# Signed edges without negated copies, and a walk over two key rows in turns

**Profile.** One profiled execution on the slowest core, in us unless ns is written; L12 is line 12 of the kernel. 1 busy time (PEld: TensorE's weight loads), 2 busy tenths in 40 slices (PEclk: granted clock), 3 DMA queues, 4 the chain that ended last, 5 costly groups with the idle time before them and its releaser, 6 DMA issues.

```text
span 616.0 us, 21533 instructions; the slowest of 8 cores (600.7 to 616.0 us)
## 1 busy us (share of the span) xinstructions
PE 515.4 (84%) x9166; PEld 425.8 (69%) x9166; DVE 511.6 (83%) x904; ACT 450.1 (73%) x907; POOL 346.9 (56%) x246
## 2 busy tenths in 40 slices
PE   4799798799778898988998886889777779997992
PEld 3577576567555666665786565788777679997992
DVE  1488789888989999899899983846999999996874
ACT  1387676688788987869977884457976678895694
POOL 0266455676988978889788985622755550000102
PEclk9899999999999999999999988879998998997997
DMA  7543725231223231232321005010130361310013
GB/s 187 136 89 99 161 78 137 60 116 36 70 71 104 75 99 37 72 98 78 104 64 42 3 1 103 3 36 2 31 43 3 37 156 19 38 23 17 4 38 102
DMA packets 32191, 41.13 MB, mean 67 GB/s; under 512 B 2592, under 2 KB 20704, under 8 KB 32096
## 3 DMA queue, kind: packets, MB, share of 16 engines
q1 hardware_dynamic: 31120, 38.97, 26.2%
q10 hardware_dynamic: 976, 0.79, 0.5%
HBM read 29.23 MB, written 4.23 MB: 54 GB/s over the span
## 4 chain that ended last, share of the span: by engine, by line
PE 33%; DVE 25%; ACT 17%; issue 13%; DMA 6%; SPq 3%; POOL 2%; DVEq 0%; ACTq 0%; POOLq 0%
PE ps L851 10%; DVE room L1293 8%; ACT room L936 6%; PE ps L804 6%; DVE room L1348 5%; PE ps L785 5%; PE ps L856 4%; ACT ps L970 4%; DMA room<-room 4%; ACT room L1022 2%; PE ps L686 2%; PE ps L728 2%; PE ps L860 2%; DVE room L1318 2%; DMA adj_in<-a_scratch 2%
## 5 line engine op out<-in xcount | busy, mean ns | idle before, releaser
L532 POOL TENSOR_TENSOR room<-room 128x1024 f16<-128x1024 f32 x112 | 219.5, 1969 | 96.5 <-ACT room L936 91.1
L936 ACT ACTIVATE room<-room,consts 128x1024 f32<-128x1024 f32 x128 | 148.2, 1157 | 66.8 <-DVE room L1293 65.9
L851 PE MATMUL ps<-room 128*128 128x130 bf16 (+3 forms) x2048 | 173.4, 216 | 27.5 <-DVE room L1348 14.5
L804 PEld LDWEIGHTS ps<-room 128*128 128x128 bf16 (+1 forms) x4096 | 139.3, 99 | 62.7 <-issue 43.6
L804 PE MATMUL ps<-room 128*128 128x65 bf16 (+1 forms) x4096 | 146.5, 195 | 32.3 <-DVE room L1318 26.9
L1022 ACT ACTIVATE room<-adj_in,b_step 128x1024 bf16<-128x1024 f32 (+1 forms) x144 | 142.0, 1043 | 40.3 <-DVE room L1348 34.1
L1293 DVE SCALAR_TENSOR_TENSOR room<-ps,clip_hi 128x1024 f32<-128x1024 f32 x128 | 154.8, 1210 | 11.3 <-PE ps L785 10.4
L851 PEld LDWEIGHTS ps<-room 128*128 128x128 bf16 x2048 | 132.4, 100 | 32.6 <-DVE room L1348 16.8
L785 PE MATMUL ps<-room 128*128 128x512 f16 x512 | 133.2, 383 | 10.4 <-DMA room<-room 10.4
L856 PE MATMUL ps<-room,edge 128*128 128x65 bf16 x1376 | 129.2, 197 | 3.1 <-issue 3.1
L1348 DVE TENSOR_TENSOR room<-room,edge 128x1024 bf16<-128x1024 bf16 (+1 forms) x144 | 106.6, 774 | 19.2 <-ACT room L1022 11.0
(11 more groups left out here) (125 smaller groups left out, 521.8 us busy)
## 6 DMA issues: line engine op xcount, KB each, us to landing
adj_in<-adjT SPq DMA_DIRECT2D x32, 512.0 KB, 3.9
room<-room SPq DMA_DIRECT2D x32, 128.0 KB, 2.4
adj_in<-a_scratch SPq DMA_DIRECT2D x8, 512.0 KB, 8.6
room<-room SPq DMA_DIRECT2D x32, 64.0 KB, 2.1
xk<-x SPq DMA_DIRECT2D x4, 512.0 KB, 4.2
x_scratch<-xk SPq DMA_DIRECT2D x4, 512.0 KB, 3.5
xt_wh<-x_scratch SPq DMA_DIRECT2D x1, 2048.0 KB, 10.9
xt_wh<-xT SPq DMA_DIRECT2D x3, 512.0 KB, 6.2
```

What stands on the lines that cost most here:

```text
L532: nc.gpsimd.tensor_tensor(probs_lo[:, k % LOWS, :, :], probs[:, k % PROBS, :, :], probs_hi[:, k % PROBS, :, :], ALU.subtract).then_inc(s_l ...
L804: last = nc.tensor.matmul(ps[:, 4 + k % 2, t * DV:t * DV + width], p[:, slot, j, t * P:t * P + P], v[:, c, h, j, :], start=(j == 0 and t = ...
L851: last = nc.tensor.matmul(o[:, 0:DX if both else DV], g_bufs[:, m % 4, tok], w[:, h, jt, 0:DX if both else DV], start=first, stop=False, s ...
L936: nc.scalar.activation(probs[:, k % PROBS, :, :], probs[:, k % PROBS, :, :], ACT.Exp, scale=0.125, bias=consts[:, 0:1]).then_inc(s_e0, 1)
```

**Starting point.**

| | us |
|---|---|
| Median of 3 runs | 614.71 (610.95 to 616.3) |
| Profiled execution, its own time | 617.75 |
| Its span on the slowest core (core 4) | 616.0 |
| Spans of the 8 cores | 600.7 to 616.0 |
| TensorE matmul busy, of the span | 515.4 (84%) |
| VectorE busy | 511.6 (83%) |
| ScalarE busy | 450.1 (73%) |
| GpSimd busy | 346.9 (56%) |
| VectorE busy from 200 to 300 us (layer 0) | 93.12 of 100 |
| TensorE, VectorE and GpSimd busy from 440 to 480 us (layer 1) | 31.59, 38.88 and 22.93 of 40 |
| The same from 520 to 560 us | 35.92, 37.14 and 0.00 of 40 |

**Task.**

```
# layer 0: attention in chunks of 256 keys, softmax inside each chunk
scores = clip(q @ k.T / 8, -10, 10); scores = where(mask == 0, -10, scores)
x = layernorm(x + layernorm(sum over chunks of softmax(scores) @ v, through Wo, + x))
# layer 1: graph attention
e = s_src[i] + s_dst[j]; e = where(e > 0, e, 0.2 * e); e = where(adj != 0, e, -inf)
x = layernorm(x + elu(softmax(e) @ Wh))
```

**Change tried.** The edges become 0 and -1. The conversion compares with zero and subtracts one, and the clip bound multiplies by -160 where it multiplied by 160. In layer 1 g is a logical AND in place of a minimum, n is g + edge in place of g - edge, and the wide tiles multiply the negative edges with w itself. The copies y, their 20 GpSimd instructions and their semaphore go; TensorE waits for both halves of w. Apart from that, the conversion and the clip bound run through their 2 x 512 elements with the two key rows innermost (first element of both rows, second element of both rows, and so on), where they ran through one row after the other.

```diff
--- before.py
+++ after.py
@@ -51,9 +51,6 @@
 SLOTS = 3
 PIECES = 2 * H
 PT = NT // 2
-WIDE = PT // 2
-WIDE_ALL = PIECES // 2
-Y_TILES = WIDE_ALL * WIDE + (PIECES - WIDE_ALL) * PT
 DMA = 16
 
 
@@ -96,11 +93,6 @@
 
 def narrow_before(m):
     return sum(not wide(p, jt) for p, jt in SEQ[:m])
-
-
-def y_at(q, jt):
-
-    return q * WIDE + jt % PT // 2 if q < WIDE_ALL else WIDE_ALL * WIDE + (q - WIDE_ALL) * PT + jt % PT
 
 
 def side_jobs():
@@ -223,8 +215,7 @@
 
         sizes = {"q16": 4096, "k16": 4096, "v_hi": NC * H * DV, "v_lo": NC * H * D, "probs": PROBS * 1024, "low": LOWS * 512,
                  "parts": 1024, "ctx": 2048}
-        sizes1 = {"w_hi": H * NT * DX // 2, "w_lo": H * NT * DX // 2, "y_hi": Y_TILES * DV // 2,
-                  "y_lo": Y_TILES * DV // 2, "steps": 2 * HALF, "g": 2 * HALF, "n": 2 * HALF,
+        sizes1 = {"w_hi": H * NT * DX // 2, "w_lo": H * NT * DX // 2, "steps": 2 * HALF, "g": 2 * HALF, "n": 2 * HALF,
                   "ctx1": NT * F, "prod_b": PT * DX}
         room = sb("room", [P, max(sum(sizes.values()), sum(sizes1.values()))], F32)
         place = {}
@@ -254,8 +245,6 @@
 
         w_hi = place["w_hi"].bitcast(BF16).rearrange("p (h t d) -> p h t d", h=H, t=NT)
         w_lo = place["w_lo"].bitcast(F16).rearrange("p (h t d) -> p h t d", h=H, t=NT)
-        y_hi = place["y_hi"].bitcast(BF16).rearrange("p (t d) -> p t d", d=DV)
-        y_lo = place["y_lo"].bitcast(F16).rearrange("p (t d) -> p t d", d=DV)
         step_bufs = place["steps"].bitcast(BF16).rearrange("p (u n) -> p u n", u=4)
         g_bufs = place["g"].bitcast(BF16).rearrange("p (u n) -> p u n", u=4)
         n_bufs = place["n"].bitcast(BF16).rearrange("p (u n) -> p u n", u=4)
@@ -333,7 +322,6 @@
         s_pr = sem("products_made")
         s_wh = sem("w_high_made")
         s_wlo = sem("w_low_made")
-        s_yp = sem("y_made")
         s_st = sem("steps_made")
         s_g = sem("g_made")
         s_n = sem("n_made")
@@ -627,19 +615,6 @@
                 nc.gpsimd.tensor_tensor(w_lo[:, place_h, tiles, :], prod(r), w_hi[:, place_h, tiles, :],
                                         ALU.subtract).then_inc(s_wlo, 1)
 
-            def make_y(r):
-
-                _, kh, place_h = W_PIECES[r]
-                q = 2 * place_h + kh
-                tiles = slice(PT * kh, PT * kh + PT, 2 if q < WIDE_ALL else 1)
-                at = slice(y_at(q, 0), y_at(q, PT - 1) + 1)
-                pool.wait_ge(s_wh, r + 1)
-                nc.gpsimd.tensor_scalar(y_hi[:, at, :], w_hi[:, place_h, tiles, DV:DX], -1.0, 0.0,
-                                        ALU.mult, ALU.add).then_inc(s_yp, 1)
-                pool.wait_ge(s_wlo, r + 1)
-                nc.gpsimd.tensor_scalar(y_lo[:, at, :], w_lo[:, place_h, tiles, DV:DX], -1.0, 0.0,
-                                        ALU.mult, ALU.add).then_inc(s_yp, 1)
-
             pool.wait_ge(s_xy0, 2)
             nc.gpsimd.tensor_scalar(gat_y0[:, :, :], gat_y0[:, :, :], -1.0, 0.0, ALU.mult, ALU.add).then_inc(s_y0, 1)
             for r in range(len(W_PIECES)):
@@ -648,7 +623,6 @@
                     products_low(r)
                 if r == 1:
                     norm_factors(GT, s_ln2)
-                make_y(r)
                 if r == 0:
                     for i in range(2):
                         add_beta(NG - 1, i)
@@ -832,10 +806,11 @@
                 _, t0, n = PASSES[p]
                 r = piece(p, jt)
                 h = W_PIECES[r][2]
-                q, made = 2 * h + jt // PT, narrow_before(m)
+                made = narrow_before(m)
                 both = wide(p, jt)
                 if jt % PT == 0:
-                    pe.wait_ge(s_yp, 2 * r + 2)
+                    pe.wait_ge(s_wh, r + 1)
+                    pe.wait_ge(s_wlo, r + 1)
                 pe.wait_ge(s_g, m + 1)
                 if not both:
                     pe.wait_ge(s_n, made + 1)
@@ -851,14 +826,10 @@
                         last = nc.tensor.matmul(o[:, 0:DX if both else DV], g_bufs[:, m % 4, tok],
                                                 w[:, h, jt, 0:DX if both else DV], start=first, stop=False,
                                                 skip_group_check=True)
-                    for w, y in ((w_hi, y_hi), (w_lo, y_lo)):
-                        if both:
-                            last = nc.tensor.matmul(o[:, DV:DX], edge[:, jt, (t0 + t) * P:(t0 + t + 1) * P],
-                                                    y[:, y_at(q, jt), :], start=False, stop=False,
-                                                    skip_group_check=True)
-                        else:
-                            last = nc.tensor.matmul(o[:, DV:DX], n_bufs[:, made % 4, tok], w[:, h, jt, DV:DX],
-                                                    start=False, stop=False, skip_group_check=True)
+                    rest = edge[:, jt, (t0 + t) * P:(t0 + t + 1) * P] if both else n_bufs[:, made % 4, tok]
+                    for w in (w_hi, w_lo):
+                        last = nc.tensor.matmul(o[:, DV:DX], rest, w[:, h, jt, DV:DX],
+                                                start=False, stop=False, skip_group_check=True)
                 last.then_inc(s_o1, 1)
 
 
@@ -1121,11 +1092,15 @@
                 dve.wait_ge(s_fill, JOB[job] + 1)
                 return ps[:, bank_of(job), :]
 
+            def in_turns(a):
+
+                return a.rearrange("p j n -> p n j")
+
             def make_edge(s):
                 g, c = divmod(s, NC)
                 dve.wait_ge(s_adj[s % 2], DMA * (s // 2 + 1))
-                nc.vector.tensor_scalar(edge[:, 2 * c:2 * c + 2, g * GROUP:(g + 1) * GROUP], adj_in[:, s % 2, :, :],
-                                        0.0, None, ALU.not_equal).then_inc(s_edge, 1)
+                nc.vector.tensor_scalar(in_turns(edge[:, 2 * c:2 * c + 2, g * GROUP:(g + 1) * GROUP]),
+                                        in_turns(adj_in[:, s % 2, :, :]), 0.0, 1.0, ALU.is_equal, ALU.subtract).then_inc(s_edge, 1)
 
             def low(job):
 
@@ -1154,8 +1129,9 @@
 
                 g, c = divmod(s, NC)
                 dve.wait_ge(s_edge, s + 1)
-                nc.vector.tensor_scalar(clip_hi[:, s % 2, :, :], edge[:, 2 * c:2 * c + 2, g * GROUP:(g + 1) * GROUP],
-                                        2 * CLIP, -CLIP, ALU.mult, ALU.add).then_inc(s_ch, 1)
+                nc.vector.tensor_scalar(in_turns(clip_hi[:, s % 2, :, :]),
+                                        in_turns(edge[:, 2 * c:2 * c + 2, g * GROUP:(g + 1) * GROUP]),
+                                        -2 * CLIP, -CLIP, ALU.mult, ALU.add).then_inc(s_ch, 1)
 
             def make_wa(part):
 
@@ -1346,11 +1322,11 @@
                 if m >= 4:
                     dve.wait_ge(s_o1, m - 3)
                 nc.vector.tensor_tensor(g_bufs[:, m % 4, 0:n * P], step_bufs[:, m % 4, 0:n * P], there,
-                                        ALU.min).then_inc(s_g, 1)
+                                        ALU.logical_and).then_inc(s_g, 1)
                 if not wide(p, jt):
                     dve.wait_ge(s_g, m + 1)
                     nc.vector.tensor_tensor(n_bufs[:, made % 4, 0:n * P], g_bufs[:, m % 4, 0:n * P], there,
-                                            ALU.subtract).then_inc(s_n, 1)
+                                            ALU.add).then_inc(s_n, 1)
 
             def scale1(p):
 
```

**Forecast.** VectorE was taken as the fullest engine of layer 0, and in layer 1 TensorE as waiting for VectorE's masks. 614.7 - 6 + 5 = 613.7 us, taken as 612.5 us for earlier first masks; range 603 to 621 us.

**After the run.** Slower: a run takes 19.8% more time than it did.

The changed kernel takes 735.08 us (733.44 to 744.79, 4 runs); the kernel before took 613.98 us beside it (610.95 to 616.3, 4 runs). The ratio is 1.198, with a 95% interval of 1.191 to 1.205: a fifth slower, 121 us. In some executions of either kernel one die runs at a lower clock and takes longer (744.79 us is such a one); the ratios and their intervals leave those out.

A forecast was written before the change was run, and what follows sets the result against it.

The forecast's parts named there:

- the price of the walk: Layer 0, clip bound: rows in turns lose its neighbouring-element advantage, 272 ns x 32 = 8.7 us more of VectorE.
- the conversion should stay about as it is: Layer 0, VectorE's conversion to edges: 662 ns at best from 4-byte input, about unchanged; waits inside may change.
- the 5 us that the prediction put on the path: Layer 0: of the clip bound's 8.7 us more of VectorE, +5 us on the path, since VectorE has a little slack.
- The way to the other side: Layer 0: both instructions at most 1324 ns, 32 us of VectorE, half on the path, near 625 us; slower by over 1% 0.24.
- The gain in layer 1: Layer 1: 18.9 us of GpSimd copies removed, masks shorter by 0.43 us for each us, 8 us, counted as -6 us.
- The prediction's last 1.2 us: First masks after layer 0 may start a little earlier, so 612.5 us was taken in place of 613.7 us.
- a logical AND costs what a minimum did: Layer 1, g: the logical AND should cost what the minimum did, so no change in time.

**Why the prediction was wrong.**

It forecast 612.5 us, within 603 to 621, and the kernel took 735.1 us.

**The main cause.** Once in each of layer 0's 32 steps VectorE converts the adjacency to bf16 edges and makes the clip bound from them. The change makes it write these bf16 elements in turns into two key rows, so that no element is written beside the one in front of it. That alone takes the two instructions from shortest runs of 662 and 390 ns to 2764 and 2727 ns. In 64 runs it is 139.5 us of VectorE, the fullest engine of that layer, and 123 us of them became the kernel's. With the walk alone taken back, the kernel took 611.6 us. With only the output in turns it took 738.5 us, with only the input in turns 610.9 us, in one run each.

**The step that failed: the price of the walk.** The prediction said that the clip bound would lose only the advantage of neighbouring 2-byte elements, 272 ns in each of 32 steps, and that the conversion should stay about as it is. The sign was right for the clip bound and the size was off by more than eight times: its mean rose by 2.3 us, and the conversion's by 2.06 us. The 272 ns came from the conversion's fastest run, 662 ns, which was taken for the pace of an instruction that finds no neighbours. But the conversion before wrote its 2-byte output to neighbours too. No row of the kernel before showed a write to elements apart, so no row bounded its price from above. The loss foreseen does exist: with the two rows taking turns every two elements the fastest clip bound takes 650 ns, 260 ns more than before. But the 5 us that the prediction put on the path for it don't show: that kernel took 607.9 us in its one run.

**The way to the other side.** The prediction named both instructions at half the conversion's best rate, 1324 ns, and a kernel near 625 us. It named the right two instructions and the right direction, and its rate was still twice too fast. It also put only half of VectorE's new time on the path, where 123 of 139.5 us, 88%, landed there: ScalarE's exponential and TensorE's sums both wait for VectorE, and their waits for VectorE rose from 65.9 to 181.0 us and from 26.9 to 96.9 us.

**The gain in layer 1.** The prediction put it at 6 us: GpSimd's work lengthens the masks (VectorE's step function with the edges) by 0.43 us for each of its microseconds, and 18.9 us of negated copies go. With the walk taken back, the rest of the change was worth 0.5% (0.1% to 0.9%), 3 us, so the sign was right. The way to it was not. The masks over 1024 queries fell from 94.2 to 84.8 us, but the narrow tiles' second instruction, which makes n, rose from 31.1 to 40.0 us, so that VectorE has 124.8 us of both where it had 125.3 us. The step that failed is the even spreading of a stretch's slowness over all of GpSimd's work in it. In the kernel before, only 1.9 of the 23.1 us by which masks and n overran their undisturbed time lie beside the copies, 0.10 us for each of their microseconds and not 0.43; 16.2 us lie beside the products of Wh with the key's factors and beside their low halves, which stay. That is read from the trace; the copies were not put back alone. Of the 3 us, 1.4 to 2.0 us may be the small instruction that bounds the denominator: it took up to 1066 ns beside products, and without the copies it takes 0.17 us each time, since GpSimd reaches the products at another time; it stands in the chain of waits of the kernel before with 1.9% of the stretch from 440 us to the end. This too is argued from the traces, and what the remaining microsecond is stays open. The prediction's last 1.2 us, for earlier first masks, came from no row. That a logical AND costs what a minimum did was right: over 512 queries the shortest took 395 ns with the minimum and 390 ns with the AND.

**TensorE's clock.** In the changed kernel the granted clock from 200 to 300 us is 0.81 on average, so part of the time was spent at the lower of its two levels, 1.2 GHz; before, it was 1.00 there, 2.4 GHz throughout (length, busy us of each engine (count), granted clock, DMA share, GB/s; before, then after):

```profile
200.00:300.00 100.00, 88.64 (x1497) 65.73 (x1496) 93.12 (x159) 85.22 (x219) 89.08 (x55) 1.00 0.29 80
...
200.00:300.00 100.00, 75.31 (x1031) 52.26 (x1032) 90.12 (x105) 59.69 (x151) 84.46 (x39) 0.81 0.20 57
```

TensorE was busy 75.31 of these 100 us, where it was busy 88.64, with idle stretches such as the 2.49 us behind a slow conversion. Over the whole span its busy time rose from 515.4 to 552.7 us for the same 9166 matmuls. With the walk taken back, the clock over the whole span is 0.968, against 0.907 with the walk and 0.963 before, so the lower clock comes with the walk. That the waits bring it about was not tried by itself, and what share of the 123 us it carries was not measured. By the chain of work that ended last it is not the main carrier: there TensorE's share fell from 33% of 616.0 us to 24% of 731.6 us, 203 to 176 us, while VectorE's rose from 154 to 293 us.

**What to carry to other kernels.**

An access pattern has a price on each of its two sides, and the one on the output must be looked at by itself: an order whose reads are free can have writes that cost four to seven times as much. Where two rows must be interleaved, let at least two neighbouring 2-byte elements go to one row before the other's turn, or better 16. Delay by another engine is to be added up over all instructions that it can reach, and put down to the work that overlaps them, since one price for all of that engine's work can be four times too high for the part that is taken away.

**What the runs showed of the hardware.**

- 1024 bf16 elements of each partition written one by one in turns to two rows take 2.6 to 2.8 us at their shortest, 2.5 to 2.7 ns each; written by pairs 0.65 to 0.68 us, and by 16 as fast as row after row (659 and 389 ns). The conversion is nearly as slow with rows 4160 bytes apart (2604 ns) as with rows 4096 bytes apart (2764 ns). With int32 and bf16 input the slow case takes nearly the same (2764 and 2727 ns).
- Reads one by one in turns cost nothing against pairs: 674 and 658 ns, against 681 and 650 ns. For the bf16 input a price of reads below the pace of pairs, 650 ns, would not show here.
- The Trainium skill says in "Advanced Engine Details and Errata", section "SBUF Cachelines", that accesses run at full rate while at least two in succession fall into one 16-byte line of the memory, and pay where each goes to another line. The writes here agree with it: pairs are cheap, single elements are not. The reads differ: each of them went to another row too, and 674 ns, where row after row took 662 ns, is no penalty; the measurement decides, so in this case the rule holds for VectorE's writes alone.
- Taking 18.9 us of GpSimd copies away left VectorE's 154 mask instructions over 1024 queries with the same time, 124.8 us against 125.3 us. In the kernel before, 1.9 of their 23.1 us of delay lay beside the copies.
- A subtraction of GpSimd that takes 1.89 us undisturbed took 4.10 us beside a slow clip bound of VectorE.
